# The first of four head groups takes plain fp32 query and key rows, and the projections of groups 2 and 3 move behind its scores

## The diff under test

Group 0 no longer has `f_hi` and `f_st`. Its queries go to a score bank of PSUM (`SB + 3`); ScalarE writes `f_q0` from them, with the bias added and all rows but the first copy of the 8 features set to zero, and VectorE writes `f_k0`, the keys with their bias. The scores of group 0 are then fp32 products of these, over the same 32 rows for a head. TensorE projects groups 0 and 1, then issues the scores of group 0, and projects groups 2 and 3 in the place of the six products on zeros. ScalarE computes the high parts of group 1 ahead of the first exponentials, those of group 2 between the two pairs of exponentials of group 0, and those of group 3 behind them. VectorE stacks group 1 between the two maxima of group 0; groups 2 and 3 keep their places.

```diff
+    first_bias = sb("first_bias", [P, 1])
...
-    f_hi, f_st = sb("f_hi", [P, FG, 3 * P], F32R), sb("f_st", [P, FG, 3 * P], F32R)
+    f_hi, f_st = sb("f_hi", [P, FG - 1, 3 * P], F32R), sb("f_st", [P, FG - 1, 3 * P], F32R)
+    f_q0, f_k0 = sb("f_q0", [P, P]), sb("f_k0", [P, S])
...
                 pe.wait_ge(f_act, 1)
                 pe.wait_ge(f_wq, 1)
-                pe.matmul(PS[:, QK_BANK[g], 0:P], f_wqk[:, g * P:(g + 1) * P], fT[:, 0:P], start=True, stop=True)
+                q_bank = SB + 3 if g == 0 else QK_BANK[g]
+                pe.matmul(PS[:, q_bank, 0:P], f_wqk[:, g * P:(g + 1) * P], fT[:, 0:P], start=True, stop=True)
...
             def group_scores(g, p):
 
                 pe.wait_ge(f_std, g + 1)
+                if g == 0:
+                    pe.wait_ge(f_hid, 1)
...
-                    last = pe.matmul(PS[:, SB + hh, 0:S], f_st[r, g, 0:P], f_st[r, g, P:3 * P],
-                                     start=False, stop=True, skip_group_check=True)
+                    q, kk = (f_q0[r, :], f_k0[r, :]) if g == 0 else \
+                        (f_st[r, g - 1, 0:P], f_st[r, g - 1, P:3 * P])
+                    last = pe.matmul(PS[:, SB + hh, 0:S], q, kk, start=False, stop=True, skip_group_check=True)
...
-            for g in range(FG):
+            for g in (0, 1):
                 group(g)
...
                 if k == 0:
-                    keep_clock(pe, IDLE_S, bank(PT))
+                    group(2)
+                    group(3)
...
             def high(g):
 
-                act.wait_ge(f_lb, 2)
                 act.wait_ge(f_QK, g + 1)
...
-            for g in range(FG - 1):
-                high(g)
+            act.wait_ge(f_lb, 3)
+            act.wait_ge(f_QK, 1)
+            act.activation(f_q0[:], PS[:, SB + 3, 0:P], ACT.Identity, bias=first_bias[:],
+                           scale=const[:, C_FIRST:C_FIRST + 1]).then_inc(f_hid, 1)
+            high(1)
             for k in range(FG + 2):
                 for p in range(2):
...
+                    if k == 0:
+                        high(2 + p)
...
-                if k == 0:
-                    high(FG - 1)
...
-            stack(0)
-            stack(1)
+            dve.wait_ge(f_qb, 2)
+            dve.wait_ge(f_QK, 1)
+            dve.tensor_scalar(f_k0[:], PS[:, QK_BANK[0], P:3 * P], qk_bias[:, 1, 0:1], None, ALU.add).then_inc(f_std, 1)
             for k in range(FG + 1):
                 g = k - 1
                 if k < FG:
                     group_max(k, 0)
+                if k == 0:
+                    stack(1)
...
+            pool.tensor_tensor(first_bias[:], qk_bias[:, 0, 0:1], const[:, C_FIRST:C_FIRST + 1], ALU.mult)\
+                .then_inc(f_lb, 1)
...
+    c[:, C_FIRST] = part == 0
```

More of the change, by code:

```diff
@@ L50 @@
 C_ID, C_MASK, C_IOTA, C_LOW = 0, P, 3 * P, 3 * P + E
-N_CONST = C_LOW + 2
+C_FIRST = C_LOW + 2
+N_CONST = C_FIRST + 1
 V_CTX, V_LAT, V_LN1, V_LN2, V_BQ, V_BK = 0, 2, 4, 6, 8, 8 + FG
@@ L313, in kv_columns @@
             slice(XV + 512 * n, XV + 512 * n + 512)
-    IDLE_START, IDLE_LN2, IDLE_T, IDLE_S, IDLE_LN3 = 10, 10, 3, 6, 8
+    IDLE_START, IDLE_LN2, IDLE_T, IDLE_LN3 = 10, 10, 3, 8
     COPY_ACT = (0, 1)
@@ L839, in high @@
             def high(g):
-                act.wait_ge(f_lb, 2)
                 act.wait_ge(f_QK, g + 1)
                 for j, cols in enumerate((slice(0, P), slice(P, 3 * P))):
-                    act.activation(f_hi[:, g, cols], PS[:, QK_BANK[g], cols], ACT.Identity,
+                    act.activation(f_hi[:, g - 1, cols], PS[:, QK_BANK[g], cols], ACT.Identity,
                                    bias=low_bias[:, j, g:g + 1], scale=const[:, C_LOW + j:C_LOW + j + 1])\
                        .then_inc(f_hid, 1)
-            for g in range(FG - 1):
-                high(g)
+            act.wait_ge(f_lb, 3)
[3 more added lines that the diff above has]
+            high(1)
             for k in range(FG + 2):
@@ L1029, in stack @@
             def stack(g):
-                dve.wait_ge(f_qb, 2)
-                dve.wait_ge(f_hid, 2 * g + 2)
+                dve.wait_ge(f_hid, 2 * g + 1)
                 for j, cols in enumerate((slice(0, P), slice(P, 3 * P))):
-                    last = dve.scalar_tensor_tensor(f_st[:, g, cols], PS[:, QK_BANK[g], cols],
-                                                    qk_bias[:, j, g:g + 1], f_hi[:, g, cols].bitcast(F32),
+                    last = dve.scalar_tensor_tensor(f_st[:, g - 1, cols], PS[:, QK_BANK[g], cols],
+                                                    qk_bias[:, j, g:g + 1], f_hi[:, g - 1, cols].bitcast(F32),
                                                     ALU.add, ALU.subtract)
```

## The program it belongs to

```python
def _causal_attention(nx, Wqkv, bqkv, Wo, bo):
    qkv = nx @ Wqkv + bqkv                       # nx: (4, 256, 128)
    q, k, v = jnp.split(qkv, 3, axis=-1)
    q, k, v = (t.reshape(B, S, 16, 8) for t in (q, k, v))
    scores = jnp.einsum('bqhd,bkhd->bhqk', q, k) / jnp.sqrt(8.0)
    scores = jnp.where(causal, scores, finfo.min)
    attn = jax.nn.softmax(scores, axis=-1)
    out = jnp.einsum('bhqk,bkhd->bqhd', attn, v).reshape(B, S, D)
    return out @ Wo + bo

nx = _layernorm(x, ln1_w, ln1_b)
x = x + _causal_attention(nx, ...)
nx2 = _layernorm(x, ln2_w, ln2_b)
return x + _moe_ffn(nx2, ...)
```

## Baseline

| What | Value |
|---|---|
| median of three runs | 154.96 us (154.23 to 156.37) |
| the profiled execution's own time | 154.91 us |
| its span on core 1, the slowest | 153.0 us (all cores 149.4 to 153.0) |
| busy: TensorE, VectorE, ScalarE | 131.3, 92.9, 75.6 us |
| 109 to 113 us: VectorE, ScalarE busy | 1.21 and 2.38 of 4.00 us |
| 113 to 117 us: VectorE, ScalarE busy | 3.95 and 3.22 of 4.00 us |
| 117 to 121 us: VectorE, ScalarE busy | 3.69 and 4.00 of 4.00 us |
| granted clock of TensorE, 109 to 130.4 us | 1.00 |

### Profiler output for the unedited kernel

How to read it: one execution, slowest core, us unless ns; L and a number is a source line. 1 busy time by engine, 2 the same in 40 slices (tenths; PEclk the granted TensorE clock), 3 DMA queues, 4 the chain that set the end, 5 groups by cost and what they waited for, 6 DMA issues and landing times. The chain is left out here.

```text
span 153.0 us, 3169 instructions; the slowest of 8 cores (149.4 to 153.0 us)
## 1 busy us (share of the span) xinstructions
PE 131.3 (86%) x1206; PEld 96.0 (63%) x1206; DVE 92.9 (61%) x214; ACT 75.6 (49%) x189; POOL 68.3 (45%) x70
## 2 busy tenths in 40 slices
PE   6546878999999959999799799888898798899990
PEld 2135857998778728665575575455464566499980
DVE  1189089999968480665905905967469994353122
ACT  3125755866766431755605605500179984466550
POOL 2006634999999986456663463822400000120001
PEclk9997589999999995999999999999999999999999
DMA  5799995000000089950000000000000000000000
GB/s 89 210 296 326 336 338 176 4 4 0 0 0 4 6 282 288 307 221 4 0 2 4 0 4 0 0 4 0 0 0 2 4 0 6 0 0 0 4 0 17
DMA packets 4927, 11.25 MB, mean 74 GB/s; under 512 B 808, under 2 KB 1584, under 8 KB 4912
## 3 DMA queue, kind: packets, MB, share of 16 engines
q1 hardware_dynamic: 4624, 10.84, 22.6%
q10 hardware_dynamic: 288, 0.21, 0.9%
HBM read 10.98 MB, written 0.07 MB: 72 GB/s over the span
## 5 line engine op out<-in xcount | busy, mean ns | idle before, releaser
L993 DVE TENSOR_SCALAR arena_x<-arena_x 128x1024 f32<-128x1024 f32 x16 | 16.4, 1034 | 19.0 <-ACT arena_x L823 19.0
L823 ACT ACTIVATE arena_x<-PS 128x1024 f32<-128x1024 f32 x16 | 15.5, 1022 | 23.6 <-PE PS L520 23.6
L520 PE MATMUL PS<-qS,kT 32*128 32x256 f32 x256 | 17.7, 417 | 0.7 <-issue 0.6
L1175 POOL TENSOR_TENSOR arena_a<-arena_a 128x512 f32<-128x512 f32 x8 | 11.2, 1396 | 14.7 <-DVE arena_a L944 14.6
L520 PEld LDWEIGHTS PS<-qS,kT 32*128 32x128 f32 x256 | 14.0, 199 | 3.7 <-issue 3.1
L1203 POOL TENSOR_TENSOR xs<-arena_x 128x512 f32<-128x512 f32 x8 | 10.2, 1274 | 13.3 <-DVE arena_x L993 13.3
L557 PE MATMUL PS<-arena_x,xv 128*32 128x256 f32 x256 | 15.4, 382 | 0.0
L98 PE MATMUL PS<-idle 128*128 128x512 bf16 x40 | 11.7, 442 | 1.3 <-POOL idle L1162 1.3
L557 PEld LDWEIGHTS PS<-arena_x,xv 128*32 128x32 f32 x256 | 7.6, 109 | 6.6 <-issue 1.7
L886 ACT ACTIVATE k_t<-PS,arena_a 128x128 f32<-128x128 f32 x32 | 9.1, 365 | 5.0 <-PE PS L688 5.0
L944 DVE TENSOR_TENSOR arena_a<-PS,arena_a 64x512 f32<-64x512 f32 x16 | 11.0, 688 | 0.2
(11 more groups left out here) (189 smaller groups left out, 310.9 us busy)
## 6 DMA issues: line engine op xcount, KB each, us to landing
arena_a<-in_experts SPq DMA_DIRECT2D x8, 514.0 KB, 10.4
arena_a<-in_a_w SPq DMA_DIRECT2D x4, 256.0 KB, 7.8
arena_a<-in_a_wvo SPq DMA_DIRECT2D x2, 512.0 KB, 9.6
arena_x<-in_x_w SPq DMA_DIRECT2D x4, 256.0 KB, 9.5
xwq<-in_x_w SPq DMA_DIRECT2D x1, 512.0 KB
x_wo<-in_x_wo SPq DMA_DIRECT2D x1, 512.0 KB
f_wqk<-in_f_wqk SPq DMA_DIRECT2D x1, 512.0 KB
arena_a<-in_a_rope SPq DMA_DIRECT2D x1, 256.0 KB, 6.6
```

The lines of the kernel that those rows point to most:

```text
L520: last = pe.matmul(PS[:, SB + i, c * S:(c + 1) * S], kT[r, n, part, ks], qS[r, n % 2, part * S:(part + 1) * S], start=(part == 0), stop=(p ...
L823: act.activation(xp[:, s % 2, 2 * m:2 * m + 2, :, :].rearrange("p i c n -> p (i c n)"), PS[:, SB + 2 * m:SB + 2 * m + 2, :].rearrange("p a ...
L993: dve.tensor_scalar(p, p, CLIP_LO, CLIP_HI, ALU.max, ALU.min).then_inc(x_clip, 1)
L1175: pool.tensor_tensor(rot[:, k % 2, 0, :], rot[:, k % 2, 0, :], rot[:, k % 2, 1, :], ALU.add)\
```

## A guess before measuring

The prediction took ScalarE, then VectorE, to set the end where the change acts. It summed -0.95 + 0.74 + 0.55 to a loss of 0.3 us, most of it reaching the end: 155.2 us, range 154.2 to 156.1 us.

## Timing with the edit

Run time went up by 1.9%.

The changed kernel takes 158.59 us (median of 7 runs, 156.94 to 159.79) against 154.94 us (154.06 to 156.37) for the kernel before. The ratio is 1.0191, with a 95% interval of 1.014 to 1.0241: slower by 1.4 to 2.4%, or about 3 us. Some runs, whatever the kernel, are slower on one half of the chip; the ratio leaves them out and the medians do not, so the ratio is the number to go by.

A forecast was written before the change was run, and what follows sets the result against it.

The forecast's parts named there:

- The first maximum starts 0.95 us earlier.: Start of the changed attention: high parts shrink and both stacks leave the path, so the first maximum starts near 112.8 us.
- Two heads of fp32 scores: TensorE, fp32 scores: two heads take 0.9 us one after the other; overlap should bring them to 0.45 to 0.65 us.
- All of that and 0.3 us more are given back at the stack of group 2.: VectorE: stack 1 (0.74 us) and a wait for high parts (0.55 us) outweigh the 0.95 us gained; loss 0.3 us.
- VectorE's wait for the high parts of group 2: VectorE, done with the second maximum at about 114.7 us, waits 0.6 us; stack 2 starts near 115.3 us.
- The exponentials ahead of them: ScalarE: the first exponentials end near 114.4 us, with the high parts of group 2 (0.9 us) behind them.
- TensorE keeps real work in place of the products on zeros, so its clock stays at 1.00, with a fall given 4%.: TensorE: real work replaces the products on zeros, so the clock was expected to stay at 1.00; a fall got 4%.
- the longer gap before the first transposes: TensorE, ahead of the first transposes: a fall of the clock in this gap adds up to 3 us; chance 4%.
- A fall would cost up to 3 us, with a chance of 4%.: TensorE's clock falling ahead of the first transposes would add up to 3 us to the kernel; chance 4%.
- The forecast of 155.2 us: Whole kernel: 155.2 us, range 154.2 to 156.1 us, with a 93% chance of staying within 2%.

## Review

### Why the kernel got slower, and where the prediction failed

The main cause is TensorE's clock. The change opened an idle gap of 1.41 us between the first scores of group 1 and the first transposes, where the kernel before stood idle for 0.27 us. Behind it the granted clock fell from 1.00 to 0.50 (2.4 to 1.2 GHz) on six of eight cores. The attention, measured from the start of the transposed rows `fT` to the start of the last sum `x3`, took 23.03 to 26.40 us there, against 21.48 us on the two cores that kept their clock and 20.88 to 20.91 us in the kernel before. With six products on zeros in the gap the clock held on all cores and the ratio to the kernel before dropped from 1.0191 to 1.0041. The kernel before, with only its own six products left out, had the same kind of gap (1.31 us), and its clock fell on four cores of eight. The gap is thus the cause, and the new fp32 products are not: alone, with the projections and the six products on zeros in their old place, they left the clock at 1.00 (ratio 1.0039).

The Trainium skill, page "TensorE: Matmul & The Clock Gate", section "HAM oscillation — how this bites in real kernels", describes waits of TensorE between bursts of products that send it back to half rate, so that the next burst starts slow. These traces agree in kind: four transposes behind the gap took 1.09 us on the slowest core and 0.63 us on a core that kept its clock. They differ in size: the waits of the page's example are about 3 to 5 us long, and here 1.41 us was enough, so the measurement decides. The same page, section "What's actually happening", says that the moment of the transition is not tied to the start of the kernel and varies from run to run. The two cores that had the same gap and kept their clock, and the two prices of a fall (1.57 us and 4.92 us), are in keeping with it; no run here shows that this is their reason.

The prediction point by point:

- *The first maximum starts 0.95 us earlier.* It starts 0.91 us earlier (3.30 us behind fT against 4.21). Two heads of fp32 scores take 0.63 us, in the forecast range of 0.45 to 0.65 us, against 0.90 us one after the other. The mechanism was right.
- *All of that and 0.3 us more are given back at the stack of group 2.* The mechanism was right and the size off: the stack starts 6.04 us behind fT against 5.45, and the stretch grew by 0.58 us. The mis-sized term is VectorE's wait for the high parts of group 2: 0.81 us, where 0.55 to 0.6 was put. The exponentials ahead of them ended 5.05 us behind fT, where the forecast had about 4.85 (114.4 us, with `fT` at 109.55). The projection of group 2, now behind two pairs of fp32 scores, ended 0.02 us ahead of the high parts and held them up by 0.15 us at most. With the division moved into that wait the stretch took 20.82 us and the kernel was level with the one before (ratio 1.0003).
- *TensorE keeps real work in place of the products on zeros, so its clock stays at 1.00, with a fall given 4%.* This is the step that failed. The two projections do take about as long as the six products (1.41 and 1.36 us from their start to that of the next scores). But the six had filled a wait for ScalarE's exponentials, 1.31 us when they were left out. In the changed kernel these exponentials are done before the projections end, so TensorE runs through and ends the first scores of group 1 about 0.55 us earlier than before, while the division that it waits for next comes 0.6 us later. Work of the same length was in place, and the idle time behind it was 1.14 us longer all the same. The forecast named "the longer gap before the first transposes" and put no number to it. An estimate from its own terms gives up to 1.25 us more: scores up to 0.95 us earlier, and the stack ahead of the division 0.3 us later.
- *A fall would cost up to 3 us, with a chance of 4%.* It cost 1.57 us on five cores and 4.92 us on one, above that bound. In the kernel's time it made 1.5% of the 1.9% (1.0191 against 1.0041), or about 2.3 us, within it. The chance was wrong more than the price: all four runs of the changed kernel that the ratio counts have cores at a mean clock of 0.924 to 0.944, where no core of the kernel before is under 0.950 in any of its twenty comparable runs.
- *The forecast of 155.2 us* is close to what the kernel does without the fall: 155.38 us with six products on zeros in the gap. Its loss of 0.3 us was 0.58 us in the attention.

### What to carry to other kernels

When a change moves or removes filler work on TensorE, write down where TensorE's last product ends and where the next one can start, before and after; the same amount of work can stand on the wrong side of a wait. These runs give no length below which a gap is safe, as the next section shows. On eight cores the slowest one counts, so a fall that hits only some cores was still paid in all four comparable runs of the changed kernel. A repair with no filler is to look for an operation that is ready while another engine waits ahead of it: here one division ahead of one stack closed both waits.

### What the runs showed of the hardware

- A single idle time of 1.31 to 1.41 us, in a stretch in which TensorE was otherwise busy, was followed by half clock on four and on six of eight cores. One of 0.27 us in the kernel before, at the same place, was not, on any core.
- The length of one gap does not settle it. In the kernel before, near 100 us, TensorE stood idle for 1.25 to 1.27 us on every core and the clock stayed at 1.00 on all eight. Near 54 us two idle times of about 1.0 and 0.65 us stand close together, and half clock followed on five of the eight. The first of these on core 1:

```profile
100.02 1.13 PE L570 MATMUL PS<-x_wo,v_sb 128*128 128x128 f32 x8 [1.26 <-DVE v_sb L1002]
```

- The same gap has different prices on cores that run the same program in the same execution: 0, 1.57 and 4.92 us.
- Two fp32 products of 256 columns over 32 rows, on different partitions, take 0.63 us for both, against 0.45 us for one product over 128 rows. The Trainium skill, page "TensorE: Matmul & The Clock Gate", section "Part 3: Packing small matmuls — row/col tiling", has such products run side by side. Here a pair took 0.63 us where two one after the other would take 0.90 us, an estimate from the 0.45 us of one.
